# Wide attention: other PSUM banks for scores, P's transposes and V, and another order of work on four engines

## The edit

The four banks become two tiles of two banks: one for the scores (512 columns of each bank, all in use) and P's transposes, one for V alone. The order of the heads in PSUM changes with it, so that a tile's scores fill two whole banks; the mask writes them to the same places in SBUF as before. V now waits only for the copy of the last V, and scores for the mask of the last scores and the copy of P's last transposes. The wait for V's copy moves from the scores to the values. TensorE takes the scores of tile i-2 in step i (before i-3) and V of tile i-3 (before i-2), and its order within a step becomes Q, output projection, x transpose, P transposes, K, V, scores, values. GpSimd, ScalarE and VectorE call their stages in another order too; no stage's computation changes.

```diff
-        ps_svt = ps("ps_svt", [P, 4, 512])
+        ps_sp = ps("ps_sp", [P, 2, 512])
+        ps_v = ps("ps_v", [P, 2, 512])
         ps_o = ps("ps_o", [P, 2, GROUP, P])
-        scores_ps = ps_svt[:, :, 0:QUADS * SEQ]
-        v_ps = ps_svt[:, 0:2].rearrange("p b (n d) -> p b n d", d=D1)
-        pt_ps = ps_svt[:, 2:4].rearrange("p b (n t) -> p (b n) t", t=P)
+        scores_ps = ps_sp[:].rearrange("p a (b c) -> p b a c", b=2)
+        v_ps = ps_v[:].rearrange("p b (n d) -> p b n d", d=D1)
+        pt_ps = ps_sp[:].rearrange("p b (n t) -> p (b n) t", t=P)
...
@@ GpSimd
-                for stage, behind in ((rotate(1), 2), (divide, 4), (add_bias, 5), (rotate(0), 1), (subtract_max, 3),
-                                      (own_product, 6)):
-                    if stage is subtract_max and isinstance(i, int):
+                for stage, behind in ((rotate(1), 2), (subtract_max, 3), (add_bias, 5), (own_product, 6), (rotate(0), 1),
+                                      (divide, 3)):
+                    if stage is own_product and isinstance(i, int):
                         for g in weighed_in(i):
                             pair_up(g)
...
@@ TensorE
             def project_v(i, t, v):
                 if late(t, 1):
-                    pe.wait_ge(s_taken, t)
+                    pe.wait_ge(v_ready, t)
...
             def scores(i, t, v):
                 pe.wait_ge(moved[0][v % 2], 16 * PIECES + 8 * PIECES * (t - v % 2))
-                pe.wait_ge(v_ready, t + 1)
+                if late(t, 1):
+                    pe.wait_ge(s_taken, t)
                 if late(t, 2):
                     pe.wait_ge(pt_ready, t - 1)
...
-                            mm = pe.matmul(scores_ps[rows, h, j * SEQ:(j + 1) * SEQ], whole[0][of, v % 2, h // 2, j, rows],
+                            mm = pe.matmul(scores_ps[rows, h // 2, h % 2, j * SEQ:(j + 1) * SEQ], whole[0][of, v % 2, h // 2, j, rows],
...
             def values(i, t, v):
                 pe.wait_ge(pt_ready, t + 1)
+                pe.wait_ge(v_ready, t + 1)
...
             def step(i, u):
-                for stage, behind in ((project(0), 1), (out_project, 5), (x_transpose, 0), (scores, 3), (project(1), 1),
-                                      (p_transpose, 4), (project_v, 2), (values, 4)):
+                for stage, behind in ((project(0), 1), (out_project, 5), (x_transpose, 0), (p_transpose, 4), (project(1), 1),
+                                      (project_v, 3), (scores, 2), (values, 4)):
...
@@ ScalarE
-                for stage, behind in ((o_copy, 5), (v_copy, 3), (normalise, 0), (x_copy, 0), (p_copy, 4), (exponential, 3)):
-                    if stage is p_copy and isinstance(i, int):
+                for stage, behind in ((o_copy, 5), (normalise, 0), (exponential, 3), (x_copy, 0), (p_copy, 4), (v_copy, 3)):
+                    if stage is exponential and isinstance(i, int):
                         for g in weighed_in(i):
                             weigh(g)
-                    if stage is exponential and isinstance(i, int):
+                    if stage is v_copy and isinstance(i, int):
                         for g in loaded_in(i):
...
@@ VectorE
-                dve.tensor_tensor(sd[:, v].rearrange("p (h j) s -> p h (j s)", h=4), scores_ps,
-                                  bc(later_keys[:].rearrange("p j s -> p (j s)"), 1, 4), ALU.add).then_inc(s_taken, 1)
+                dve.tensor_tensor(sd[:, v].rearrange("p (b a j) s -> p b a (j s)", b=2, a=2), scores_ps,
+                                  bc(bc(later_keys[:].rearrange("p j s -> p (j s)"), 1, 2), 1, 2), ALU.add)\
+                   .then_inc(s_taken, 1)
...
+                when(mask, 3)
+                when(maximum, 3)
                 when(rotate(0), 1)
                 if isinstance(i, int) and i in (1, 2):
                     combine(1 if i == 1 else 3)
                     near.sums(0 if i == 1 else 2)
                 when(residual, 5)
-                when(mask, 3)
-                when(maximum, 3)
                 if isinstance(i, int) and i == 2:
                     near.aggregate(1)
                     near.aggregate(2)
+                when(add_up, 3)
                 when(rotate(1), 1)
...
                 if isinstance(i, int):
                     for g in summed_in(i):
                         combine(g)
-                when(add_up, 3)
                 when(own_sum, 6)
```

More of the change, by code:

```diff
@@ L1524, in project_v @@
                 if late(t, 1):
-                    pe.wait_ge(s_taken, t)
+                    pe.wait_ge(v_ready, t)
                 for b in range(2):
                     for half in range(2):
-                        mm = pe.matmul(ps_svt[half * SEQ:(half + 1) * SEQ, b], xt[:, v, b * SEQ:(b + 1) * SEQ],
+                        mm = pe.matmul(ps_v[half * SEQ:(half + 1) * SEQ, b], xt[:, v, b * SEQ:(b + 1) * SEQ],
                                        k.l1_wv[:, half], start=True, stop=True)
```

## The computation

```python
q, k, v = split_heads(x @ Wq), split_heads(x @ Wk), split_heads(x @ Wv)   # x: (128, 64, 128), 16 heads of 64
q, k = apply_rope(q), apply_rope(k)
sim = einsum('bid,bjd->bij', q, k) * 64 ** -0.5        # causal mask: later keys get -inf
attn = softmax(sim, axis=-1)
out = einsum('bij,bjd->bid', attn, v)
return out.reshape(...) @ Wo + bo                      # added to x by the caller
```

## Baseline

| | |
|---|---|
| median of 3 runs | 1819.02 us (1818.46 to 1820.56) |
| profiled execution | 1821.34 us, span 1819.5 us, mean granted clock 0.944 |
| busy over the span | TensorE 1600.0 us (88%), VectorE 1429.1 (79%), GpSimd 1410.0 (77%), ScalarE 955.4 (53%) |
| wide attention | from about 720 to 1450 us of the span |
| there, for one tile | VectorE: 1.22 + 0.68 + 0.68 us for each rotation, 1.21 mask, 1.22 maximum, 1.22 sum; GpSimd: 2.39 us for each rotation, 1.90 subtract, 1.90 divide |
| moves of Q and K | 16 DMAs for a tile, 64 KB each, 2.0 us from issue to landing |

### Its profile

The page is one execution under the profiler, slowest core; times in us unless marked ns, Lnnn a source line. Parts: engine busy times, 40 slices in busy tenths (PEclk is TensorE's granted clock), DMA queues, the critical chain, the costliest instruction groups (busy, mean ns, idle before and its releaser), DMA issues. The chain is left out here.

```text
span 1819.5 us, 63420 instructions
## 1 busy us (share of the span) xinstructions
PE 1600.0 (88%) x24717; PEld 1344.4 (74%) x24719; DVE 1429.1 (79%) x3215; ACT 955.4 (53%) x2012; POOL 1410.0 (77%) x1270
## 2 busy tenths in 40 slices
PE   4999999999998455799999999999999679829886
PEld 2888888777777454688888788888888459728776
DVE  6988888888885852888998998888888475678775
ACT  3788888778773413255455444444444271036554
POOL 3887787988895544899899999888888437677776
PEclk9999999999998766899999999999999878959999
DMA  9000050000000312544544334343343137452222
GB/s 257 18 10 6 8 194 15 20 17 17 16 14 1 110 50 84 129 113 111 127 120 110 94 96 99 96 98 97 97 98 97 33 117 220 130 177 81 75 76 57
DMA packets 155077, 154.08 MB, mean 85 GB/s; under 512 B 37246, under 2 KB 106944, under 8 KB 154160
## 3 DMA queue, kind: packets, MB, share of 16 engines
q1 hardware_dynamic: 128912, 125.14, 25.5%
q0 software_dynamic: 6704, 15.61, 2.9%
q10 hardware_dynamic: 19312, 11.48, 2.4%
HBM read 58.77 MB, written 26.71 MB: 47 GB/s over the span
## 5 line engine op out<-in xcount | busy, mean ns | idle before, releaser
L1452 POOL TENSOR_TENSOR wa_rot<-wa_rot,wa_cross 128x1024 f32<-128x1024 f32 x128 | 306.9, 2397 | 43.9 <-DVE wa_cross L1670 42.9
L417 POOL TENSOR_TENSOR choice<-choice,sa_mx 128x1024 f32<-128x1024 f32 x128 | 245.4, 1917 | 77.1 <-DVE sa_mx L665 76.2
L1518 PE MATMUL wa_ps_qk<-wa_xt,l_w 128*128 128x128 f32 x2048 | 269.0, 286 | 16.6 <-DVE wa_cross L1670 13.8
L1518 PEld LDWEIGHTS wa_ps_qk<-wa_xt,l_w 128*128 128x128 f32 x2048 | 244.5, 196 | 29.5 <-DVE wa_cross L1670 12.3
L1667 DVE TENSOR_TENSOR wa_rot<-wa_ps_qk,cos 128x1024 f32<-128x1024 f32 x128 | 155.6, 1216 | 36.7 <-PE wa_ps_qk L1518 36.6
L1617 ACT COPY wa_pt<-wa_ps_svt 128x1024 f32<-128x1024 f32 x64 | 64.9, 1015 | 219.4 <-PE wa_ps_svt L1554 219.4
L665 DVE TENSOR_REDUCE sa_mx<-choice 128x16 f32<-128x1024 f32 x128 | 154.7, 1209 | 0.0
L1458 POOL TENSOR_TENSOR wa_sd<-wa_sd,wa_mx 128x1024 f32<-128x1024 f32 x64 | 121.9, 1904 | 33.3 <-DVE wa_mx L1683 32.9
L545 PEld LDWEIGHTS sa_ps_o<-sa_vbd,sa_pt 128*64 128x64 f32 x4096 | 135.8, 138 | 11.5 <-issue 8.0
L545 PE MATMUL sa_ps_o<-sa_vbd,sa_pt 128*64 128x18 f32 x4096 | 140.0, 211 | 1.8 <-DVE sa_o L694 1.8
L534 PE MATMUL sa_ps_st<-ident,choice 128*128 128x128 f32 x1024 | 135.7, 275 | 4.4 <-ACT choice L606 1.5
(11 more groups left out here) (317 smaller groups left out, 4058.6 us busy)
## 6 DMA issues: line engine op xcount, KB each, us to landing
wa_whole<-wa_rot SPq DMA_DIRECT2D x1024, 64.0 KB, 2.0
choice_dram<-sa_zero_rows SPq DMA_DIRECT2D x32, 256.0 KB, 3.3
choice<-choice_dram ACTq DMA_DIRECT2D x22, 256.0 KB, 3.8
x_res<-in_x_dram SPq DMA_DIRECT2D x16, 256.0 KB, 6.5
sa_ctx_t<-in_ctx_t_dram SPq DMA_DIRECT2D x64, 64.0 KB, 1.8
c_index<-in_index_dram SPq DMA_DIRECT2D x2, 2048.0 KB, 7.7
xn_dram<-choice SPq DMA_DIRECT2D x16, 256.0 KB, 3.0
cs_ctx_t<-in_ctx_t_dram SPq DMA_DIRECT2D x16, 256.0 KB, 2.9
```

The costliest lines, as they stand in the source:

```text
L417: pool.tensor_tensor(sd[:, v % 4], sd[:, v % 4], mx[:, v % 4].unsqueeze(2).to_broadcast([P, H0, SEQ]), ALU.subtract).then_inc(sub_ready, 1)
L1452: pool.tensor_tensor(rot[n][:, v % 2], rot[n][:, v % 2], cross[n][:], ALU.add)\
L1518: mm = pe.matmul(ps_qk[:, half, j * P:(j + 1) * P], weight[:, half, j], xt[:, v], start=True, stop=True)
```

## Measured

Slower: a run takes 4.6% more time than it did.

The changed kernel takes 1903.46 us (median of 4 runs, 1900.95 to 1910.03) against 1819.79 us before (4 runs): 1.0457 times the time before (95% interval 1.0428 to 1.0487), 84 us slower. The profiled execution took 1910.03 us, with a span of 1908.1 us.

The account below looks back on a forecast made before the run. The prediction took TensorE to set the pace in the wide attention, busy 99.00 of 100 us. Changeovers 12.5 plus drain 5 minus VectorE stalls 6 gave about 11 us saved: 1808 us, range 1795 to 1823.

Parts of the forecast that it names:

- The work on TensorE stays the same: Wide attention: TensorE's matmuls keep number and shape; undoing waits alone returns only about 4 us; changeovers can shrink.
- The sum: Whole kernel: 12.5 + 5 - 6, about 11 us saved.
- The rival that it named for the slower side: Wide attention: merged changeovers save nothing, scores wait for K's moves, K for VectorE; 0.2 us a step, about 1830 us; slower 0.18.
- Changeovers between array shapes: TensorE's wide-attention steps: three changeovers instead of five, about 0.1 us each; 0.2 us saved in 64 steps, 12.5 us.
- VectorE's extra work: Wide attention, adding first FFN's results: 5.4 us in 100, 16 over some 300; 6 charged to TensorE as stalls before K.
- the moves of K: Between K's projection and its scores: they need some 14 us; in the rival, scores wait for them with one step.
- The drain: End of the wide attention: scores come one step sooner, K's moves need some 14 us, so about 5 us gained.

Follow-up runs that it names:

- the padding: Changed kernel plus 143 increments of an unread semaphore on TensorE's queue ahead of the wide attention's pipeline: 1864.5 us, 1.0245 times the time before.
- the padding ahead of the first FFN: Changed kernel with the same 143 increments moved to the start of TensorE's program in the first FFN: 1862.12 us, 1.0187 times the time before.

## Review

### Why the prediction was wrong

The prediction was 1808 us, a gain of 11 us; the kernel became 84 us slower, 1903.46 us.

**The main cause: TensorE loads its code again in the loop.** The four-step loop of the wide attention on TensorE has 1584 instructions of 64 bytes. The change lengthened the steps ahead of it by 114 instructions, so that the loop, which lay in seven blocks of 16 KB, reaches six instructions into an eighth. While it lay in seven, TensorE's instruction queue was silent from 1150 to 1350 us; now it brings 18 packets of 16 KB there. TensorE stands still for about 5 us at the head of a pass, and over the next 7.2 us its granted clock is 0.54, nearly all of it at 1.2 GHz. With the changed kernel's loop shifted back into seven blocks, Q of tile 0 to Q of tile 63 took 710.1 us instead of 779.6; with nothing of the change but a shift of the kernel before into eight blocks, it took 772.8 instead of 688.1; with a shift that stayed in seven it took 685.7. So by the traces 69.5 of the 91.5 us that the stage lost are this, and the other order of work is the remaining 22.0. The profiled execution of the changed kernel was the slowest of its four, so 69.5 is on the high side: by the medians the shift back gave 39 us although the stage began 20.2 us later for the padding, which makes 59.

The Trainium skill, "Runtime: NRT & Kernel Launch", section "Instruction fetch mechanics", says that TensorE's instruction memory has 128 KiB and is refilled in blocks of 16 KiB, and that a taken branch to a block that it does not hold stalls. The packet size (2.13 MB in 130 packets) and the stall (4.6 to 5.2 us at the head of six passes) agree with this case. The same section calls the memory a queue for sequential code that is only two blocks deep; here the measurement decides otherwise, since a loop of seven blocks was loaded in its first pass and brought no packet in the passes behind it. Eight blocks are the section's whole 128 KiB, and a loop in eight was loaded again all the same; why is open.

**The work on TensorE stays the same: the step that failed.** The prediction held that matmuls stay the same in number and shape, and from that that only changeovers and waits could move the time. They did stay the same (TensorE has 24717 matmul records in both). What failed is the silent second half: that equal instructions cost the same to deliver, wherever they lie. The sum had no term for it, and the runs put 59 to 70 us there. The rival that it named for the slower side, scores that wait for moves at 0.2 us a step and 1830 us, describes the smaller loss only, and at about half its size (12 us for 22).

**Changeovers between array shapes: 0.2 us saved a step, 12.5 us** (64 times 0.2 would be 12.8). Right in direction and nearly in size. Over the last 27 tiles, with the loop in seven blocks and no extra work about, a step takes 10.67 us against 10.83 before (288.2 against 292.5 us for 27): 0.16 us. Sixty-four times that would be 10 us, but it was earned only where nothing waited. Two undisturbed steps beside each other show where it comes from. The scores take 0.98 us until the next group begins instead of 1.09, now that the values, which use 64x64 pieces as well, come right behind them, and the x transpose 0.11 instead of 0.20. K, in turn, takes 1.98 instead of 1.89, now that V, of another shape, comes right behind it.

**VectorE's extra work: 6 us of stalls.** Too small, and put on one engine alone. (The extra itself was read as 5.4 us in 100; its instructions add up to 6.9, from 13.8 us between 900 and 1100 us before.) Over the first 36 tiles the new order loses 26.3 us (421.9 against 395.6), with the loop in seven blocks. Scores wait for the moves in 18 places there, 20.5 us in all, where before they did not wait once; the waits of Q and K for VectorE rise from 6.6 to 11.6 us.

The forecast put the moves of K at some 14 us, counted them as a gain at the end, and otherwise had them only in its rival. The 14 us are right: undisturbed, the last move of a tile lands 13.9 us after its K projection starts, in both orders. What was not worked out is the room. These are TensorE's K and the scores of the same tile, in the old order and in the new one (undisturbed steps):

```profile
1378.54 2.05 PE L1518 MATMUL wa_ps_qk<-wa_xt,l_w 128*128 128x128 f32 x16
...
1399.01 1.16 PE L1544 MATMUL wa_ps_svt<-wa_whole 64*64 64x64 f32 x64
```

```profile
1234.47 2.05 PE L1519 MATMUL wa_ps_qk<-wa_xt,l_w 128*128 128x128 f32 x16
...
1248.87 1.16 PE L1546 MATMUL wa_ps_sp<-wa_whole 64*64 64x64 f32 x64
```

The old order left 20.5 us, the new one leaves 14.4. That is 0.5 us more than the moves need, so a small lag of VectorE or GpSimd uses it up. With the changed kernel's loop in seven blocks, the last move lands on average 16.8 us after K in the first 12 tiles, 15.2 us in the next 24 and 13.9 us in tiles 36 to 61. The scores start within 0.4 us of that landing, so right at the end of the wait, in 11 of 12, 15 of 24 and 1 of 26 of these tiles. So by the trace the missing room is what costs, and the extra work is a part of what fills it; no run gave the scores their second step back. Taking 8 of 128 columns for VectorE's extra work gave back 6.7 us over the first 36 tiles, and the same for ScalarE's and GpSimd's 6.9 us, in both cases only from tile 12 on. The first 12 tiles are 15 us slower whichever is shortened. They hold TensorE's straight code and the first pass of the loop, and beside the waits for moves (9.8 us in 7 places from 760 to 890 us, with the padding right ahead of the stage) the trace has 6.1 us of idle time in 4 places that nothing in the profile ends. With the padding ahead of the first FFN that idle time was 2.3 us and the 12 tiles took as long; no run changed this part by itself.

**The drain: 5 us gained.** From Q of tile 63 to the last matmul of the stage it is 39.4 us instead of 42.8: 3.4 us gained, less than forecast; the last scores wait 3.06 us for their moves.

**The sum.** In the stage's own time: 69.5 us for code, 26.3 lost by the order in the first 36 tiles, 4.3 gained in the rest, 3.4 gained at the end, and 1.3 from a later first Q: 89.4 us, the difference of the two traces at the stage's last matmul. The medians differ by 84 us, since the profiled execution after the change was the slowest of its four.

Open: why the changed kernel shows the long standstill only at the head of six of the loop's 14 passes (near 906, 1055, 1156, 1256, 1355 and 1450 us), never in two in a row, with a shorter one of up to 2.3 us in the values between, and the old order, in eight blocks too, in 11; and whether a loop of eight blocks stays in place at some other address.

### What to carry to other kernels

When an engine whose loop is long is the limit, count its instructions and where the loop starts in blocks of 16 KB: here a loop in seven blocks cost nothing after its first pass, and the same loop in eight cost about 60 to 85 us of 1820, though its length had not grown. A wait called "issue" at the head of a loop, packets in the instruction queue inside it and a lower clock right behind are the sign; a handful of instructions ahead of the loop, moved or removed, is the test, and costs of the padding itself have to be taken out by comparing the stage alone. And before a stage is given one step instead of two for its data, set the time that the data needs beside the time that is left: 13.9 us against 14.4 held in undisturbed steps, and failed in 15 of the 24 tiles from 12 to 35, where the other engines had extra work.

### What the hardware showed beyond the prediction

- A loop of 1584 or 1586 instructions on TensorE was loaded again in eight blocks (start at instruction 13013, in two kernels) and not in seven (starts at 12899, 12959 and 13156).
- One standstill of 5.0 us cost 8.3 us: behind it Q (with a second stop of 0.63 us) and the output projection took 6.9 us instead of 3.7. Behind a like one of 4.56 us the granted clock was 0.54 over 7.2 us.
- A semaphore increment on TensorE's queue took 0.15 us: 143 delayed the first Q by 21.5 us, 60 by 8.8 us. Moved ahead of the first FFN, where TensorE was idle for 5.3 us, the 143 made 23.75 us of it.
- VectorE's addition of the first FFN's results, 128x512, took 734 ns in the old order and 1026 ns in the new one. With GpSimd's pairing cut from 1280 to 250 ns it took 750 ns.
